# A new order of four raw weight buffers, and the first high parts made earlier

## The diff under test

A function raw_slot gives the buffer of a unit. Units 0 to 3 keep theirs; units 4 to 9 take 2, 3, 0, 1, 2, 3, where they had 0, 1, 2, 3, 0, 1. So unit 4 waits for unit 2's last low part, unit 5 for unit 3's, and units 6 and 7 for what is made of units 0 and 1. ScalarE makes the high parts of pieces 8, 9 and 10 behind the exponentials of the last two groups of the first attention and behind their last result; pieces 3 and 7 follow the first modulation, and piece 11 follows the first exponentials of the second layer.

```diff
+        def raw_slot(unit):
+
+            return unit if unit < RAW_SLOTS else (unit - WHOLE) % RAW_SLOTS
+
         def raw_of(unit, c0, n):
 
-            return raw[:, unit % RAW_SLOTS, c0:c0 + n]
+            return raw[:, raw_slot(unit), c0:c0 + n]
...
         def raw_landed(eng, unit):
-            eng.wait_ge(l_raw[unit % RAW_SLOTS], 16 * (unit // RAW_SLOTS + 1))
+            eng.wait_ge(l_raw[raw_slot(unit)], 16 * (unit // RAW_SLOTS + 1))
...
-                        before = i - RAW_SLOTS
+                        before = max(k for k in range(i) if raw_slot(k) == raw_slot(i))
...
-                    sp.dma_start(dst, weights[i]).then_inc(l_raw[i % RAW_SLOTS], 16)
+                    sp.dma_start(dst, weights[i]).then_inc(l_raw[raw_slot(i)], 16)
...
                     exponential(4 * n + 2)
                     exponential(4 * n + 3)
+                    if n >= 2:
+                        high(1)
                 results(GROUPS - 1)
+                high(1)
                 modulate(0, 0, SHIFT1, SCALE1)
-                high(3)
+                high(2)
...
                 exponents(0)
                 high(1)
                 queries((0, 1), 1)
-                high(2)
```

## The computation

```python
x = x + L0(x, cond)                       # first attention, q = k = v
shift1, scale1, gate1, shift2, scale2, gate2 = split(cond @ ada_w + ada_b)
x1 = ln(x) * (1 + scale1) + shift1
q, k, v = split(x1 @ qkv_w + qkv_b)       # 256 -> 3 x 16 heads x 128
attn = softmax(q @ k.T / sqrt(128)) @ v
y = x + gate1 * (attn @ out_w + out_b)
x2 = ln(y) * (1 + scale2) + shift2
out = x + y + gate2 * (gelu(x2 @ ffn_w1 + b1) @ ffn_w2 + b2)
```

## Baseline

| | before |
|---|---|
| median of 3 runs | 137.56 us (129.71, 137.56, 137.65) |
| profiled execution, its own time | 130.67 us |
| its span on the slowest core | 128.9 us |
| TensorE busy | 115.8 us, 90% |
| VectorE busy | 84.7 us, 66% |
| ScalarE busy | 58.9 us, 46% |
| GpSimd busy | 56.0 us, 43% |
| chain that ended last | TensorE 64%, VectorE 22%, DMA 6% |

### Its profile

The page is one execution under the profiler, slowest core; times in us unless marked ns, Lnnn a source line. Parts: engine busy times, 40 slices in busy tenths (PEclk is TensorE's granted clock), DMA queues, the critical chain, the costliest instruction groups (busy, mean ns, idle before and its releaser), DMA issues.

```text
span 128.9 us, 2430 instructions; the slowest of 8 cores (123.1 to 128.9 us)
## 1 busy us (share of the span) xinstructions
PE 115.8 (90%) x927; PEld 104.5 (81%) x927; DVE 84.7 (66%) x178; ACT 58.9 (46%) x167; POOL 56.0 (43%) x57
## 2 busy tenths in 40 slices
PE   5989797999996999975999999999999996997990
PEld 4539564568895999965999999999999995987990
DVE  3127458477699568399194685967847979496372
ACT  3233464563550685190065471655706831392420
POOL 3000490000190077999504919559194506073500
PEclk9999999999999999999599999999999999999999
DMA  2999999920000006999370053000000000000002
GB/s 80 221 297 330 341 347 386 370 64 5 0 3 0 3 0 158 320 364 392 104 300 0 0 168 158 5 0 0 0 0 5 0 3 0 5 3 3 0 0 81
DMA packets 2590, 14.54 MB, mean 113 GB/s; under 512 B 273, under 2 KB 785, under 8 KB 1170
## 3 DMA queue, kind: packets, MB, share of 16 engines
q1 hardware_dynamic: 2432, 14.25, 33.2%
q10 hardware_dynamic: 146, 0.14, 0.3%
HBM read 14.12 MB, written 0.26 MB: 112 GB/s over the span
## 4 chain that ended last, share of the span: by engine, by line
PE 64%; DVE 22%; DMA 6%; ACT 3%; issue 2%; POOL 1%; DVEq 0%; ACTq 0%
PE bank L286 26%; DMA raw<-in_weights 6%; PE bank L601 5%; PE bank L422 4%; PE bank L434 4%; PE bank L621 4%; DVE ln_work L1136 4%; PE bank L449 3%; PE bank L710 3%; PE bank L608 3%; DVE mx L899 3%; PE bank L399 2%; ACT V L820 2%; PE bank L484 2%; PE bank L408 2%
## 5 line engine op out<-in xcount | busy, mean ns | idle before, releaser
L334 POOL TENSOR_TENSOR w_lo<-raw,w_hi 128x512 fp32r<-128x512 f32 x21 | 27.0, 1313 | 30.6 <-ACT w_hi L750 30.6
L820 ACT ACTIVATE V<-bank,nm 128x128 f32<-128x128 f32 x32 | 11.4, 368 | 24.1 <-DVE nm L1013 24.1
L334 POOL TENSOR_TENSOR last_lo<-raw,last_hi 128x512 fp32r<-128x512 f32 x9 | 12.5, 1390 | 6.8 <-ACT last_hi L750 6.8
L286 PE MATMUL bank<-mod_hi,w_hi 128*128 128x256 f32 x48 | 13.9, 290 | 0.0
L286 PE MATMUL bank<-mod_hi,w_lo 128*128 128x256 f32 x48 | 13.5, 281 | 0.0
L286 PE MATMUL bank<-mod_lo,w_hi 128*128 128x256 f32 x48 | 13.5, 280 | 0.0
L286 PE MATMUL bank<-last_hi,q_hi 128*128 128x256 f32 x64 | 12.8, 299 | 0.0
L899 DVE TENSOR_REDUCE mx<-bank 128x2 fp32r<-128x512 f32 x16 | 10.0, 684 | 4.1 <-PE bank L422 4.1
L1013 DVE TENSOR_REDUCE nm<-bank 128x4 f32<-128x512 f32 x8 | 5.5, 692 | 10.8 <-PE bank L601 10.8
L784 ACT ACTIVATE pt<-bank 128x512 f32<-128x512 f32 x16 | 9.0, 599 | 4.8 <-PE bank L434 4.7
L286 PEld LDWEIGHTS bank<-last_hi,q_hi 128*128 128x128 f32 x64 | 10.1, 194 | 0.3 <-DVE q_hi L1026 0.2
(11 more groups left out here) (125 smaller groups left out, 294.2 us busy)
## 6 DMA issues: line engine op xcount, KB each, us to landing
raw<-in_weights SPq DMA_DIRECT2D x10, 1024.0 KB, 9.4
adaw<-in_ada_w SPq DMA_DIRECT2D x1, 1536.0 KB, 9.9
row<-in_rows SPq DMA_DIRECT2D x1, 1536.0 KB, 21.5
X<-in_x SPq DMA_DIRECT2D x1, 256.0 KB, 3.4
out<-ctxT SPq DMA_DIRECT2D x2, 128.0 KB, 1.7
fst<-in_first ACTq DMA_DIRECT2D x1, 132.0 KB, 3.3
sml<-in_small SPq DMA_DIRECT2D x1, 90.0 KB, 3.1
mrow<-in_cond ACTq DMA_DIRECT2D x1, 2.0 KB
```

Of the source, the lines that this page charges most:

```text
L286: last = nc.tensor.matmul(bank, l(k), r(k), start=(start and i == 0), stop=(stop and i == len(terms) - 1))
L334: pool.tensor_tensor(low_of(unit, c0, PIECE), raw_piece(p), high_of(unit, c0, PIECE).bitcast(F32), ALU.subtract).then_inc(pool_lo, 1)
L820: last = nc.scalar.activation(probs[:, j % 2, i, :], score_bank(j)[:, i * T:(i + 1) * T], ACT.Exp, bias=nm[:, j % 2, i:i + 1], accum_out=s ...
```

## A guess before measuring

TensorE was taken as full from 42 us except for one 2.2 us wait. Gains of 0.56 + 0.4 less 0.2 us, about 0.8 us, gave 136.8 us from the median, range 128.3 to 138.0.

## On the chip

Slower: a run takes 7.9% more time than it did.

Four executions of the changed kernel took 138.64 to 138.89 us, median 138.78. The four of the kernel before beside them took 128.04, 129.71, 137.56 and 137.65 us. The ratio is given as 1.079, with an interval of 1.063 to 1.096. Each of the four executions of the new kernel had two or four cores whose TensorE ran at 0.81 of its clock for most of the time, and the ratio sets such executions against the two short ones of the old kernel, so it is no measure of the change, as the experiments show.

A forecast was written before the change was run, and what follows sets the result against it.

The forecast's parts named there:

- a cost put at 0.1 to 0.3 us: First attention: making high parts early on idle ScalarE may cost 0.1 to 0.3 us.
- a gain of 0.56 + 0.4 us: Second attention step: VectorE's 0.56 us wait for unit 4 goes, plus 0.4 us from casts and normalisation avoiding GpSimd's work.
- must hold both levels: Whole kernel: the range must cover earlier runs at 129.71 and 137.6 us, hence 128.3 to 138.0 us.
- From 42 us on, TensorE is full except for one wait of 2.2 us: From 42 us: TensorE waits only 2.2 us, for the second attention step's normalised probabilities; the change can touch nothing else.
- leaves at the same moment: Load of unit 4: it asks for other slots but leaves again at about 47.3 us, piece 11 replacing piece 3.
- Alone it may land in 4.9 us: Load of unit 4: without units 5 and 6 close behind, it may land at 52.2 us, before VectorE is ready at 54.16.
- meeting GpSimd, put at 0.4 us: Second attention step: casts and normalisation move away from GpSimd's work, perhaps 0.5 us gained, 0.4 in the sum.
- The way to a slower time: Units 5 to 7 load together at 55.8 us, unit 5 lands late, TensorE waits 2 us more: 139.5 us; slower 0.06.

## Looking back

### Why the prediction was wrong

The forecast was 136.8 us, 128.3 to 138.0, no change within 2%; measured were 138.78 us.

**The main cause of the measured time is TensorE's granted clock of 0.81 on two or four cores in every one of the four executions; the work that the change moves made about 1.2 us of it, as 138.78 us against the 137.6 us of the kernel before's two long executions.** In the profiled execution the clock fell at 44 us and stayed: a core at 0.81 needed 93.1 us for what followed 44 us, a core at full clock 83.9 us. The same kernel, unchanged, took 129.91 and 129.94 us in two later jobs on two chips, with ratios of 1.003 (0.999 to 1.007) and 1.004 (1.000 to 1.009) to the kernel before; the two of those 24 executions that had a pair of cores at 0.81 took 138.46 and 138.75 us. The kernel before had it in 11 of 41 and 3 of 23 executions. The early high parts alone had it in none of 12, the buffer order alone in 6 of 8. What draws it, and why the first comparison drew it four times of four, stays open.

The sum failed in two terms: a cost put at 0.1 to 0.3 us measured 1.3 us, and a gain of 0.56 + 0.4 us was read from a wait that most cores don't have. At the clock of 0.81, four times of four, the time then stood above the range.

Point by point:

- The range "must hold both levels" of the kernel before, 129.71 and 137.6 us, and the forecast was the median less a gain. That step failed: at 0.81 the changed kernel took 138.5 to 138.9 us in all six executions, 0.9 to 1.3 us over the upper level, and the median 0.8 us over the bound of 138.0. The bound left 0.4 us above the upper level, and the early low parts cost 1.3 us (below). With two of these low parts held back, the one execution at 0.81 took 137.57 us, which is inside the range; it fits, but one execution doesn't prove it.
- "From 42 us on, TensorE is full except for one wait of 2.2 us" misreads the trace: behind 105 us TensorE was busy for only 18.5 of 24 us. No term of the sum rests on it.
- The load of unit 4 "leaves at the same moment", at about 47.3 us, because piece 11 takes the place of piece 3 behind ScalarE's exponentials. The order is right, the time is not: the load leaves 2.2 us behind the start of ScalarE's cast in both kernels, but on the slowest core of a later execution without the 0.81 that is at 49.26 us, and units 5 to 7 leave at 58.0 us instead of 55.8, as the work ahead of them ended later. With the buffer order alone it leaves behind two more low parts, and TensorE waits 2.2 us or more on all eight cores. So the early high parts are what makes the new order harmless, and the two together win nothing over the early parts alone (129.9 and 129.8 us).
- "Alone it may land in 4.9 us." With the buffer order alone it landed in 4.9 us on one core (50.35 to 55.22 us), in 4.7 to 6.5 us on the eight. On core 4 of the changed kernel it left at 49.31 us and VectorE still had to wait for it, 0.19 us, as the timeline has it:

```profile
56.62 0.48 DVE L887 CAST w_hi<-raw 128x512 fp32r<-128x512 f32 x1 [0.19 <-DMA raw<-in_weights]
```

  Landing thus took 7.3 us there, so the company of the next loads isn't all that sets it.
- "That gives back the 0.56 us, and perhaps 0.5 more" (0.4 in the sum), of a wait of 2.2 us that TensorE has for the second attention step. The step failed in taking one core for all. In the trace of before, three of eight cores wait 2.2 us there and five 0.6 us; in a second trace of the same kernel all eight wait 0.6 us; with the change it is at most 0.6 us. There was hardly anything to give back. Where the wait is 2.2 us, most of the difference is the length of the normalisation: it began 0.17 us behind the start of a low part on GpSimd and took 1.64 or 1.65 us, against 0.69 us on the five other cores. On core 1 of before:

```profile
57.52 1.27 POOL L334 TENSOR_TENSOR w_lo<-raw,w_hi 128x512 fp32r<-128x512 f32 x1
...
57.69 1.65 DVE L1021 TENSOR_TENSOR V<-V,rinv 128x512 f32<-128x512 f32 x1
```

  So the 0.56 us was the smaller part, and meeting GpSimd, put at 0.4 us, cost 0.96 us there.
- "The early high parts ride on idle ScalarE in the first attention and may cost 0.1 to 0.3 us there." This term was mis-sized, because it looked at ScalarE alone, and no row stood behind it. As soon as a high part is there, GpSimd makes its low part, and two of these ran into VectorE's first norm: steps of 0.22 us took 0.76 and 1.14 us, and TensorE waited 0.86 us for the norm. With these two low parts held back until the norm the kernel took 128.61 us, ratio 0.995 (0.992 to 0.998), against 129.94 us beside it: the cost was 1.3 us. It ate the small gain, which shows only without it. Whether that gain is the shorter wait or the rarer half clock, no run separates.
- The way to a slower time was that "units 5, 6 and 7 now leave together" and unit 5 comes late. They do leave together, and VectorE waited 0.63 us for unit 5 on the slowest core when the kernel ran again. TensorE did not wait there: the probabilities were done at 67.3 us, and it turned to them at 67.9. The largest such wait of VectorE, 1.84 us on one core in a later job, left 0.2 us to spare.

### What to carry to other kernels

A result of a few per cent is read from the granted clock of every core first: here the clock made nearly all of the 8%; without it the ratio was 1.003 and 1.004. Work moved to an idle engine takes its followers along; look at what starts when it is done, and what runs beside that. A wait in the slowest core's trace is a gain only if the other cores have it too.

### What the runs showed of the hardware

The 0.81 came to pairs of cores (0 and 1, 2 and 3, 4 and 5, or 6 and 7), one or two pairs at a time, while the others kept their clock: in the profiled execution cores 0 and 1 ran at 0.81 and cores 2 and 3 of the same die at 1.00.
